# A macaron block on eight cores: order and queues of the first weight transfers, and the norms of three tiles on another engine

**Trace summary.** How to read it: one execution, slowest core, us unless ns; L and a number is a source line. 1 busy time by engine, 2 the same in 40 slices (tenths; PEclk the granted TensorE clock), 3 DMA queues, 4 the chain that set the end, 5 groups by cost and what they waited for, 6 DMA issues and landing times.

```text
span 271.1 us, 4134 instructions; the slowest of 8 cores (270.0 to 271.1 us)
## 1 busy us (share of the span) xinstructions
PE 266.9 (98%) x1393; PEld 227.5 (84%) x1393; DVE 169.0 (62%) x404; ACT 110.4 (41%) x207; POOL 86.7 (32%) x161
## 2 busy tenths in 40 slices
PE   8999999999999999999999999999999999999996
PEld 7979998888888988899888888888888888888885
DVE  3678687562878878978733553435544553378973
ACT  2737564452456565566532343332442441112110
POOL 4299879686654564600000000000000000018300
DMA  6987411006001100303333312334222300000003
GB/s 161 272 230 159 145 49 40 0 2 231 2 2 52 64 2 1 117 2 115 118 116 118 116 23 96 116 116 116 58 68 109 116 2 0 1 0 2 0 39 116
DMA packets 6067, 20.98 MB, mean 77 GB/s; under 512 B 928, under 2 KB 1184, under 8 KB 6048
## 3 DMA queue, kind: packets, MB, share of 16 engines
q1 hardware_dynamic: 6048, 20.73, 24.9%
HBM read 19.68 MB, written 1.05 MB: 76 GB/s over the span
## 4 chain that ended last, share of the span: by engine, by line
PE 98%; issue 0%; ACT 0%; POOL 0%; DVE 0%; POOLq 0%
PE bank_pair L476 16%; PE side_b L476 8%; PE bank_u L476 8%; PE bank_pair L685 4%; PE bank_pair L688 4%; PE bank_pair L686 4%; PE bank_g L456 3%; PE bank_pair L456 3%; PE bank_u L456 3%; PE bank_pair L458 3%; PE side_b L458 3%; PE side_b L456 3%; PE bank_u L458 3%; PE bank_g L458 3%; PE bank_pair L457 3%; PE bank_u L457 3%
## 5 line engine op out<-in xcount | busy, mean ns | idle before, releaser
L1314 POOL TENSOR_TENSOR skip<-skip,half_bias 128x512 f32<-128x512 f32 x4 | 5.1, 1291 | 126.8 <-DVE body_tok L956 126.8
L476 PE MATMUL bank_pair<-res,xt_hi 128*128 128x512 f32 (+2 forms) x160 | 35.1, 352 | 0.0
L476 PEld LDWEIGHTS bank_pair<-res,xt_hi 128*128 128x128 f32 x160 | 26.1, 188 | 3.1 <-DVE x L1084 0.5
L933 DVE TENSOR_TENSOR res<-raw,res 128x512 fp32r<-128x512 f32 (+2 forms) x34 | 24.0, 734 | 1.7 <-ACT res L787 1.7
L787 ACT ACTIVATE res<-raw 128x512 fp32r<-128x512 f32 (+2 forms) x36 | 23.4, 683 | 0.0
L1157 DVE SCALAR_TENSOR_TENSOR hid<-hid,bank_pair 128x512 f32<-128x512 f32 x8 | 5.5, 688 | 22.3 <-ACT hid L911 22.2
L476 PE MATMUL bank_pair<-res,xt_lo 128*128 128x512 f32 (+2 forms) x80 | 18.3, 350 | 0.0
L787 ACT ACTIVATE h_hi<-hid 128x512 fp32r<-128x512 f32 x12 | 7.6, 634 | 24.5 <-DVE hid L1163 24.5
L476 PE MATMUL side_b<-res,xt_hi 128*128 128x512 f32 x64 | 17.3, 400 | 0.0
L476 PE MATMUL bank_u<-res,xt_hi 128*128 128x512 f32 x64 | 17.3, 400 | 0.0
L1157 DVE SCALAR_TENSOR_TENSOR hid<-hid,bank_g 128x512 f32<-128x512 f32 x8 | 5.5, 687 | 18.5 <-ACT hid L911 18.4
(11 more groups left out here) (330 smaller groups left out, 744.1 us busy)
## 6 DMA issues: line engine op xcount, KB each, us to landing
raw<-stream SPq DMA_DIRECT2D x16, 768.0 KB, 5.1
raw<-resident SPq DMA_DIRECT2D x5, 512.0 KB, 5.0
x<-x_rows SPq DMA_DIRECT2D x8, 256.0 KB, 3.6
skip<-resident SPq DMA_DIRECT2D x2, 512.0 KB, 6.9
out_rows<-skip SPq DMA_DIRECT2D x3, 256.0 KB, 2.1
body_tok<-resident SPq DMA_DIRECT2D x1, 512.0 KB, 5.3
raw<-resident SPq DMA_DIRECT2D x1, 272.0 KB, 6.2
body_tok<-resident SPq DMA_DIRECT2D x1, 256.0 KB, 9.4
```

Of the source, the lines that this page charges most:

```text
L476: last = pe.matmul(acc, part[:, kt * P:(kt + 1) * P], res[:, weight, o + kt * step:o + kt * step + width], start=kind == "hh" and kt == 0, ...
L933: dve.tensor_tensor(lo, src, f32(hi), ALU.subtract).then_inc(S[ready], 1)
```

**Starting point.**

| | us |
|---|---|
| time, median of 3 (272.65 to 272.68) | 272.66 |
| span of the profiled execution, slowest core (all: 270.0 to 271.1) | 271.1 |
| TensorE busy | 266.9 (98%) |
| VectorE busy | 169.0 (62%) |
| ScalarE busy | 110.4 (41%) |
| GpSimd busy | 86.7 (32%) |
| chain of waits, share on TensorE | 98% |

**Computes.**

```python
# x: (4, 1024, 512)
def _L0_ffn_ref(x, W, b, lora_A, lora_B, gate_w, gate_b):     # K = 2, 8 experts of rank 16
    base = x_flat @ W.T + b
    logits = x_flat @ gate_w.T + gate_b
    topk_logits, topk_idx = jax.lax.top_k(logits, K)
    gates = jax.nn.softmax(topk_logits, axis=-1)
    xA = jnp.einsum('nd,erd->ner', x_flat, lora_A)
    delta_all = jnp.einsum('ner,eor->neo', xA, lora_B)
    delta_topk = jnp.take_along_axis(delta_all, topk_idx[:, :, None], axis=1)
    return base + jnp.sum(delta_topk * gates[:, :, None], axis=1)

def _L0_attn_ref(x, w_qkv, w_swiglu, w_out):
    q, k, v = jnp.split(_rms(x) @ w_qkv.T, 3, axis=-1)
    q, k = _rms(q), _rms(k)
    w = jnp.exp(k)
    y = jax.nn.sigmoid(q) * (jnp.cumsum(w * v, axis=1) / (jnp.cumsum(w, axis=1) + 1e-06))
    u, g = jnp.split(y @ w_swiglu.T, 2, axis=-1)
    return x + u * jax.nn.silu(g) @ w_out.T

x = x + 0.5 * _L0_ffn_ref(_layernorm(x), ...)
x = x + _L0_attn_ref(_layernorm(x), ...)
x = x + 0.5 * _L0_ffn_ref(_layernorm(x), ...)
```

**Change tried.** LoRA-A and the gate weights come in one transfer on ScalarE's queue, split in two pieces of compute; W comes in four transfers of one 128-row block each, each piece with its own semaphore and its own place in the staging tiles, and the W products of tiles 0 and 1 are taken block by block. The norms of tiles 0 to 2 are made by VectorE with the sign turned, as before on ScalarE. The lists of the head are reordered; from about tile 5 on they are the same.

```diff
-PIECE_END = [KT * AG, KT * AG + HALF, O_B, O_K] + [O_K + (i + 1) * HALF for i in range((RES - O_K) // HALF)]
+PIECE_END = [HALF // D * AG, KT * AG] + [KT * AG + (kt + 1) * D for kt in range(KT)] + [O_K]
+PIECE_END += [O_K + (i + 1) * HALF for i in range((RES - O_K) // HALF)]
-STAGING = 4
-DVE_PIECES = (0, 1, 5, 7, len(PIECE) - 1)
+W_PIECE, B_PIECE = 2, 2 + KT
+K_PIECE, V_PIECE, Q_PIECE = (B_PIECE + 1 + 2 * i for i in range(3))
+STAGE_AT = [("raw0", 0), ("raw0", PIECE_END[0])] + [("skip", kt * D) for kt in range(KT)] + [("raw1", 0)]
+STAGE_AT += [("raw0", 0), ("raw1", D), ("body", 0), ("body", HALF), ("raw0", 0), ("raw1", D)]
+STAGE_AFTER = {K_PIECE: 1, Q_PIECE: K_PIECE, Q_PIECE + 1: K_PIECE + 1}
+DVE_PIECES = (0, 1, 10, 12)
 PE_STAGE1 = (
-    "warm:0 warm:1 warm:2 warm:3 warm:4 T1:0 warm:5 warm:6 T1:1 warm:7 warm:8 warm:9 warm:10 warm:11 AGh:0  "
-    "AGl:0 Whha:0 AGh:1 T1:2 AGl:1 Whhb:0 Wlha:0 Wlhb:0 Whla:0 TG:0 Whh:1 Wlh:1 Whlb:0 WBh:0 WBl:0 TG:1  "
-    "Whl:1 WBh:1 WBl:1 Bhh:2 Ahh:2 Bhl:2 T1:3 T2:0 Blh:2 Ahl:2 Alh:2 Bhh:3 Bhl:3 Khha:0 Ahh:3 Ahl:3 Alh:3  "
+    "warm:0 warm:1 warm:2 warm:3 warm:4 warm:5 warm:6 warm:7 warm:8 T1:0 warm:9 AGh:0 Whh0:0 AGl:0 T1:1 Wlh1:0 "
+    "Whh2:0 Wlh2:0 Whh1:0 Whl0:0 Whh3:0 Wlh3:0 Whh0:1 Whh1:1 Whl0:1 TG:0 AGh:1 AGl:1 Wlh1:1 Whl3:0 Whl1:0 Whl2:0 "
+    "Wlh0:0 Whh3:1 Whl2:1 Whh2:1 Wlh0:1 Whl3:1 Wlh2:1 Wlh3:1 WBh:0 WBl:0 TG:1 T1:2 Whl1:1 WBh:1 Bhh:2 WBl:1 T1:3 "
+    "Ahh:2 Bhl:2 T2:0 Blh:2 Ahl:2 Ahh:3 Alh:2 Bhh:3 Khha:0 Khhb:0 Bhl:3 Klha:0 Ahl:3 TG:2 Alh:3 WBh:2 WBl:2 T1:4 "
 ...
 DVE_STAGE1 = (
-    "st1:0 st1:1 st1:2 T1lo:0 T1lo:1 lo:0 lo:1 choice:0 gating:0 choice:1 TGlo:0 gating:1 st1:3 TGlo:1 x1:0  "
-    "st2:0 T1lo:2 x1:1 st2:1 st1:4 T1lo:3 T2lo:0 choice:2 gating:2 lo:5 TGlo:2 x1:2 st2:2 T1lo:4 lo:7  "
+    "st1:0 norm1:0 lo:0 st1:1 lo:1 T1lo:0 norm1:1 choice:0 gating:0 T1lo:1 st1:2 choice:1 gating:1 TGlo:0 norm1:2 "
+    "st1:3 x1:0 TGlo:1 T1lo:2 st2:0 x1:1 T2lo:0 T1lo:3 st2:1 choice:2 gating:2 st1:4 TGlo:2 x1:2 lo:10 choice:3 "
 ...
 ACT_STAGE1 = (
-    "norm1:0 T1hi:0 norm1:1 T1hi:1 hi:0 hi:1 norm1:2 hi:2 ex:0 hi:3 TGhi:0 ex:1 TGhi:1 T1hi:2 hi:4 norm1:3  "
-    "norm2:0 hi:5 T1hi:3 T2hi:0 hi:6 ex:2 norm1:4 norm2:1 TGhi:2 hi:7 T1hi:4 ksq:0 ex:3 norm2:2 T2hi:1 hi:8  "
+    "hi:0 hi:1 hi:2 T1hi:0 hi:3 hi:4 T1hi:1 hi:5 ex:0 hi:6 ex:1 TGhi:0 TGhi:1 T1hi:2 norm1:3 hi:7 norm2:0 T1hi:3 "
+    "hi:8 T2hi:0 hi:9 ex:2 hi:10 TGhi:2 norm1:4 norm2:1 hi:11 ksq:0 T1hi:4 T2hi:1 ex:3 kexp:0 norm2:2 ex:4 T2hi:2 "
 ...
 POOL_STAGE1 = (
-    "rstd1:0 rstd1:1 rstd1:2 lo:2 bias:0 lo:3 resid1:0 resid1:1 resid1:2 lo:4 resid1:3 lo:6 rstd2:0 rstd1:3  "
+    "rstd1:0 lo:2 rstd1:1 lo:3 lo:4 lo:5 lo:6 bias:0 resid1:0 rstd1:2 resid1:1 rstd1:3 lo:7 rstd2:0 lo:8 resid1:2 "
 ...
 SP_STAGE1 = (
-    "x:0 x:1 x:2 piece:0 piece:1 piece:2 gbias:0 piece:3 const:0 bias:0 x:3 piece:4 piece:5 piece:6 x:4  "
-    "piece:7 piece:8 piece:9 x:5 x:6 x:7 rec:0 rec:1")
+    "x:0 piece:2 x:1 gbias:0 piece:3 piece:4 piece:5 x:2 piece:6 x:3 bias:0 piece:7 piece:8 piece:9 piece:10 x:4 "
+    "const:0 piece:11 piece:12 x:5 x:6 x:7 rec:0 rec:1")
 ...
         def sp_piece(sp, i):
-            if i >= STAGING:
-                sp.wait_ge(S["res_hi_ready"], i - STAGING + 1)
-                piece_lo_wait(sp, i - STAGING)
+            if i in STAGE_AFTER:
+                sp.wait_ge(S["res_hi_ready"], STAGE_AFTER[i] + 1)
+                for earlier in range(STAGE_AFTER[i] + 1):
+                    if i == K_PIECE or earlier == STAGE_AFTER[i]:
+                        piece_lo_wait(sp, earlier)
 ...
         def act_piece(act, i):
-            act.wait_ge(staged[i % STAGING], 16 * (i // STAGING + 1))
+            act.wait_ge(staged[max(i, 1)], 16)
 ...
+        def dve_norm1(dve, n):
+            dve.wait_ge(S["stats1"], n + 1)
+            if n:
+                dve.wait_ge(S["t_done1"], n)
+            dve.tensor_scalar(norm[1][:, :], x0[n % len(x0)][:, :], mv_of[1][n % 2][:, 0:1], -1.0,
+                              ALU.subtract, ALU.mult).then_inc(S["norm1"], 1)
 ...
         @block.scalar
         def _(act):
+            act.dma_start(raw[0][:, 0:KT * AG], resident[:, 0:KT * AG]).then_inc(staged[1], 16)
             act.preload_act_table_set("natural_log_exp_and_others")
```

More of the change, by code:

```diff
@@ L120 @@
 PE_TAIL = (
[4 rows of a table removed]
[4 rows of a table added]
 DVE_TAIL = (
-    "x2:0 st:0 norm:0 x2:1 st:1 Tlo:0 norm:1 x2:2 st:2 norm:2 choice:0 Tlo:1 Tlo:2 x2:3 st:3 norm:3 gating:0  "
-    "choice:1 gating:1 TGlo:0 Tlo:3 choice:2 gating:2 TGlo:1 choice:3 gating:3 x3:0 x3:1 TGlo:2 TGlo:3 x3:2  "
-    "x3:3 x3:4")
+    "x2:0 st:0 norm:0 x2:1 st:1 Tlo:0 norm:1 x2:2 st:2 norm:2 choice:0 Tlo:1 Tlo:2 x2:3 st:3 norm:3 gating:0 "
+    "choice:1 gating:1 TGlo:0 Tlo:3 choice:2 gating:2 TGlo:1 choice:3 gating:3 x3:0 x3:1 TGlo:2 TGlo:3 x3:2 x3:3 "
+    "x3:4")
 ACT_TAIL = (
@@ L312, in build_program @@
         x_loaded = [sem(f"x{i}_loaded") for i in range(len(x0))]
-        staged = [sem(f"staged{i}") for i in range(STAGING)]
+        staged = [sem(f"staged{i}") for i in range(len(PIECE))]
         raw_loaded = [sem(f"raw{i}_loaded") for i in range(2)]
         out_stored = sem("out_stored")
-        staging = [raw[0], raw[1], skip_all, body_all]
+        staging = {"raw0": raw[0], "raw1": raw[1], "skip": skip_all, "body": body_all}
         def piece_in(part, i):
-            if i > 2:
+            if i >= B_PIECE:
                 a, b = PIECE[i]
@@ L323, in piece_in @@
             blocks = res[:, part, 0:O_B].rearrange("p (k c) -> p k c", k=KT)
-            return blocks[:, :, 0:AG] if i == 0 else blocks[:, (i - 1) * KT // 2:i * KT // 2, AG:AGW]
+            if i >= W_PIECE:
+                return blocks[:, i - W_PIECE, AG:AGW]
+            return blocks[:, i * KT // 2:(i + 1) * KT // 2, 0:AG]
         def staged_piece(i):
[L327 to L331, removed]
+            (a, b), (name, at) = PIECE[i], STAGE_AT[i]
+            rows = staging[name][:, at:at + b - a]
+            return rows if i >= W_PIECE else rows.rearrange("p (k c) -> p k c", k=KT // 2)
         def apart(eng):
@@ L418, in sp_piece @@
         def sp_piece(sp, i):
-            if i >= STAGING:
-                sp.wait_ge(S["res_hi_ready"], i - STAGING + 1)
-                piece_lo_wait(sp, i - STAGING)
-            a, b = PIECE[i]
-            sp.dma_start(staging[i % STAGING][:, 0:b - a], resident[:, a:b]).then_inc(staged[i % STAGING], 16)
+            if i in STAGE_AFTER:
[3 more added lines that the diff above has]
+                        piece_lo_wait(sp, earlier)
+            (a, b), (name, at) = PIECE[i], STAGE_AT[i]
+            sp.dma_start(staging[name][:, at:at + b - a], resident[:, a:b]).then_inc(staged[i], 16)
         def sp_record(sp, f):
@@ L498, in pe_lora_a_hi @@
             for kt in range(KT):
+                if n == 0 and kt % 2 == 0:
+                    pe.wait_ge(S["res_hi_ready"], kt // 2 + 1)
+                    piece_lo_wait(pe, kt // 2)
                 w, cols = ag_cols(kt)
@@ L547, in pe_bank_free, with pe_weight_wait @@
                     pe.wait_ge(S["eq_ready"], m)
+        def pe_weight_wait(pe, kind, piece):
+            if kind == "hl":
+                piece_lo_wait(pe, piece)
+            else:
+                pe.wait_ge(S["res_hi_ready"], piece + 1)
         def pe_stage1(pe, name, n):
@@ L560, in pe_stage1 @@
             elif name == "AGh":
-                if n == 0:
-                    pe.wait_ge(S["res_hi_ready"], 1)
-                    piece_lo_wait(pe, 0)
                 pe_lora_a_hi(pe, 1, n)
@@ L581, in pe_stage1 @@
                 matrix, kind, half = name[0], name[1:3], name[3:]
-                kts = {"": range(KT), "a": range(KT // 2), "b": range(KT // 2, KT)}[half]
+                kts = {"": range(KT), "a": range(KT // 2), "b": range(KT // 2, KT),
+                       **{str(kt): range(kt, kt + 1) for kt in range(KT)}}[half]
                 if kind == "hh" and half in ("", "a"):
                     pe_bank_free(pe, matrix, n)
[L585 to L590, removed]
+                if matrix == "W" and half:
+                    pe_weight_wait(pe, kind, W_PIECE + int(half))
+                elif n == 0 or n == PRE and matrix == "Q":
+                    pe_weight_wait(pe, kind, {"K": K_PIECE, "V": V_PIECE, "Q": Q_PIECE}[matrix] + (half == "b"))
                 k = 1 if matrix == "W" else 2
@@ L611, in pe_stage1 @@
                 if n == 0:
-                    pe.wait_ge(S["res_hi_ready"], 4)
-                    piece_lo_wait(pe, 3)
+                    pe.wait_ge(S["res_hi_ready"], B_PIECE + 1)
+                    piece_lo_wait(pe, B_PIECE)
                 pe_lora_b(pe, 1, n, 0)
@@ L1064, in dve_stage1 @@
                 dve_stats(dve, 1, n, x0[n % len(x0)][:, :])
+            elif name == "norm1":
+                dve_norm1(dve, n)
             elif name == "T1lo":
```

**Forecast.** TensorE was taken to bound the kernel, busy 266.9 of 271.1 us. LoRA-A 1.5 us sooner, but only 0.9 us gained at tile 2, gave 1.2 us: 272.66 - 1.2 = 271.5 us, range 270.2 to 272.9 us.

**After the run.** Change in run time: +0.45%.

| | before | after |
|---|---|---|
| time, median of 5 | 272.66 us (272.59 to 272.71) | 273.93 us (273.25 to 274.23) |
| ratio, 95% interval | | 1.0045 (1.0032 to 1.0057) |
| span of the profiled execution, slowest core | 271.1 us | 272.1 us |
| spans of the eight cores | 270.0 to 271.1 us | 271.0 to 272.1 us |

The account below looks back on a forecast made before the run.

Parts of the forecast that it names:

- The start: Head, tile 0: LoRA-A weights loaded first, nine warm-ups end near 8.2 us, LoRA-A starts about 9.5 us, 1.5 us sooner.
- The upper end of the gain: First LoRA-A product of tile 0: its wait for weights goes, so it starts 1.5 us sooner than 11.03 us.
- VectorE's chain: VectorE from 9.5 us, low part to residual, ends near 19.9 us; first product of tile 2 gains 0.9 us from 20.83.
- Later work is the same in amount, so the lead should keep: After the first product of tile 2: unchanged work amount keeps the lead, between 0.9 and 1.5 us, taken as 1.2 us.
- The sum: Whole kernel: a gain between 0.9 and 1.5 us, taken as 1.2 us, 272.66 - 1.2 = 271.5 us.
- The way that the prediction named for the other side: First 30 us: delayed transfers, queued high parts, TensorE waiting over 1.2 us; about 273.2 us; slower by over 0.2%: 0.13.

**Why the prediction was wrong.**

The forecast was 271.5 us (270.2 to 272.9), faster; the kernel took 273.93 us instead of 272.66, 1.27 us slower. The main cause: TensorE reached its first LoRA-A product 1.67 us sooner (mean of the cores, 10.69 to 9.02 us), and the steps behind it could not be fed at that pace. New losses of 2.18 us, most of them waits, and 0.43 us of work that used to be hidden, ate the lead and 0.94 us more by the last transpose of gated LoRA values in the first stage (a "gated transpose" below). A loss is here the distance between two places of TensorE's list in the trace less the usual pace of the work in between.

- **The start, right in time.** It was said that the late LoRA-A weights held the first product, and that it would then come at 9.5 us behind nine warm-ups, a transpose and a copy. It came at 8.7 to 9.3 us. On three of the eight cores the transposes stood behind the norm of tile 0, which VectorE made late (waits of 0.47 to 0.91 us), and not behind the warm-ups.
- **A term left out, 0.43 us.** The upper end of the gain was the whole 1.5 us. Before, the four transposes of tile 1 were done within the wait, in place of warm-ups; after, they stand behind LoRA-A. Work from LoRA-A to the last gated transpose grew from 81.60 to 82.03 us.
- **VectorE's chain, the step that failed most.** It was said to run unbroken from 9.5 us and to let the first product of tile 2 start at 19.9 us, 0.9 us sooner. It started at 20.0 to 21.0 us, at 19.7 to 20.8 us before: on core 6, the slowest, at 20.92 instead of 20.39 us. The estimate had x arrive in time. But LoRA-A was put beside its first tile and W's first block ahead of its second: the statistics of tile 0 began at 4.6 to 6.2 us instead of 3.4 to 4.3 us, those of tile 1 at 7.4 to 8.5 us instead of 4.4 to 5.5 us. What stood behind them in VectorE's fixed list waited too. It also had no step made longer by a neighbour. A norm was priced at 0.7 us, and 23 of the 24 took 0.47 to 0.49 us; but beside GpSimd, which now splits W's four blocks in that stretch, the remaining one, on core 6, took 1.59 us, and on seven cores a 272-column low part took 0.51 to 1.09 us instead of 0.41 to 0.44 us. And the statistics of tile 3, behind the norm of tile 2, took 1.20 us instead of 0.80 us on every core, for a reason that stays open. Lost beyond what was lost before: 1.07 us up to the gated transpose of tile 0, and 0.74 us more up to that of tile 2, where the first product waits about 0.5 us for the residual, which stands behind that norm and those statistics in the list. Of the 1.07 us some 0.3 us are no wait for VectorE: they are lost on every core, by small steps between the products with single blocks of W, and their cause is open too.
- **"Later work is the same in amount, so the lead should keep", wrong by 0.3 to 0.4 us on every core.** It was also said of the change that the lists are the same from about tile 5 on; they are the same only behind tile 6. The order of tiles 5 and 6 was rewritten too: the statistics of tile 6 moved behind the residual of tile 4, its norm behind another norm, and its transposes wait 0.3 us at 55 us. With both moved back that wait was gone, but one of 1.15 us came elsewhere, as GpSimd's list was matched to the new order, and the kernel took 275.04 us.
- **The mean for the slowest core.** The sum was made on one core. The mean of all cores rose from about 270.65 us (eleven runs) to 271.40 us (five), the slowest of eight from 270.98 to 272.04 us in the mean of the runs. So about 0.3 us of the loss is a wider spread of the cores. In the profiled execution the first tile of x was used from 4.6 to 6.2 us on, by core, where it was 3.4 to 4.3 us before; that an early start has no slack to hide such differences is argued and not shown by a run.

The way that the prediction named for the other side, transfers that delay x, and TensorE waiting for VectorE by over 1.2 us in the first 30 us, is for the most part the one that happened (1.81 us of new loss up to the gated transpose of tile 2); its price of 273.2 us was 0.7 us too low.

How far this is shown: with the norms back on ScalarE alone the kernel took 273.61 us; with LoRA-A's low part ahead of the statistics alone 274.09 us, the wait only moved; with the second tile of x ahead of W's first block alone 274.32 us, as W then held ScalarE; with the norm of tile 1 one place earlier alone 275.49 us, most of the further 1.5 us from a lower clock on single cores by an estimate from the cores' spans. With four places mended together (the norms on ScalarE, LoRA-A's low part ahead of the statistics, and the residual of tile 0 and the norm of tile 6 earlier) it took 273.29 us (ratio to before 1.0020, 1.0010 to 1.0029), half of the loss back. So none of the single edits takes the loss away. The other half is seen in the moved work, in the steps between W's blocks and in waits that the traces name (a W block that lands at 10.7 us, the norm of tile 3), but no run took those away; whether the early start can pay with the best order was not tried. The early LoRA-A transfer with all the old lists was not tried either.

**What to carry to other kernels.**

A wait filled with warm-ups is worth its whole length only if nothing real was done in it and everything behind it can also come sooner: list for each engine what must be ready in the next ten microseconds, with the landing times of its inputs. In fixed lists an instruction that waits for a transfer holds all that stand behind it, so put what is ready ahead of what is still on its way. Move such lists one stretch at a time, and look at the spread of all cores, as the slowest sets the time. Look also at what the neighbour engine does at the new place of an instruction: with LoRA-A's low part put earlier, a later norm fell beside an instruction of GpSimd and took up to 1.27 us instead of 0.48 us.

**What the runs showed of the hardware.**

**A second queue brings no bandwidth.** With LoRA-A's 272 KB on ScalarE's queue beside the first tile of x on SyncE's, the first statistics began 0.35 to 2.6 us later on each core than before (3.4 to 4.3 us, then 4.6 to 6.2 us), and in the first 8 us a core's transfers moved 1.41 MB in the mean, where they moved 1.49 MB before. The Trainium skill, "DMA: Bandwidth & Descriptors", section "Issuing engines are not separate DMA queues", says that transfers from whichever engine run on the same 16 DMA engines and interleave; the traces agree.

**VectorE beside GpSimd.** The norm (one input, a scalar for each row) took 0.47 to 0.49 us on VectorE where no large instruction of GpSimd ran beside it. Where one of 1.27 to 1.31 us did, a low part of a W block or an addition to a residual, the norm took 0.57 to 1.59 us and ended 0.28 us after GpSimd's instruction every time, in the changed kernel and in the one with LoRA-A's low part put earlier. The 272-column low part of LoRA-A (two inputs), 0.41 to 0.44 us by itself, ended 0.30 us after it and took up to 1.09 us. The Trainium skill, "SBUF — State Buffer", section "SBUF: two separate sides", says that GpSimd shares a pair of ports with a VectorE instruction that has two inputs in SBUF or runs in a two-port mode, and that the one that starts first holds the pair to its end while the other is blocked. The ends of the blocked instructions agree; that the norm runs in such a mode is not shown by a row.

**The clock can fall within the head.** Where TensorE was busy for only 1.36 of 3 us (8 to 11 us, in the run with the norm of tile 1 put earlier), the granted clock fell to 0.50 until about 14.8 us, and 512-column products took 0.43 us each instead of 0.23 us. The waits at 8 to 12 us then cost more than their own length. Cores with the mean clock of such an execution (0.993 or 0.994) were there in five of this kernel's six runs, in two of the six with tile 6 put back, and in one of five each with the norms on ScalarE and with the second tile of x ahead of W. In the changed kernel there was none in five runs.
